# Householder steps: the norm by ScalarE's square root instead of GpSimd's power, and the sum of squares by ScalarE for every row length

## The diff under test

ScalarE forms the sum of squares in all steps and writes it straight into `prods`. A second ScalarE instruction takes the square root of four times that sum into `norm2`; it sets `norm_done`. GpSimd's power, ScalarE's quarter copy with its semaphore `sum_set`, and VectorE's own sum of squares (L884) are no longer executed. L902 no longer waits for ScalarE.

```diff
-SUMS_ON_VECTOR = N // 2
+SUMS_ON_VECTOR = N
@@ scalar
                 sums = prods[k % 2]
+                sumsq = sums[:, at_x[k % 2]:at_x[k % 2] + 1]
                 if q < SUMS_ON_VECTOR:
                     act.wait_ge(x_ready, k + 1)
-                    act.activation(junk_a[:, q:N], xrow[k % 2][:, q:N], ACT.Square, scale=2.0, accum_out=sumsq4[:, :])\
-                        .then_inc(sumsq_done, 1)
+                    act.activation(junk_a[:, q:N], xrow[k % 2][:, q:N], ACT.Square, accum_out=sumsq).then_inc(sumsq_done, 1)
+                act.wait_ge(sumsq_done, k + 1)
+                act.activation(norm2[:, :], sumsq, ACT.Sqrt, scale=4.0).then_inc(norm_done, 1)
                 if q % CUT == CUT - 1:
...
-                act.wait_ge(sumsq_done, k + 1)
-                act.activation(sums[:, at_x[k % 2]:at_x[k % 2] + 1], sumsq4[:, :], ACT.Copy, scale=0.25).then_inc(sum_set, 1)
                 if k % RESCALE == RESCALE - 1:
@@ gpsimd
-            for k in range(NSTEP):
-                pool.wait_ge(sumsq_done, k + 1)
-                pool.tensor_tensor(norm2[:, :], sumsq4[:, :], half_col[:, :], ALU.pow).then_inc(norm_done, 1)
-                if k < 4:
-                    select(k)
+            for k in range(4):
+                pool.wait_ge(norm_done, k + 1)
+                select(k)
@@ vector
                 if q >= SUMS_ON_VECTOR:
                     v.wait_ge(x_ready, k + 1)
-                    v.scalar_tensor_tensor(AU[:, q:N], x_q, 4.0, x_q, ALU.mult, ALU.mult, accum_out=sumsq4[:, :])\
+                    v.scalar_tensor_tensor(AU[:, q:N], x_q, 1.0, x_q, ALU.mult, ALU.mult, accum_out=column(sums, at_x))\
                         .then_inc(sumsq_done, 1)
...
                 v.wait_ge(hh_own, at_sign)
-                v.wait_ge(sum_set, k + 1)
```

More of the change, by code:

```diff
@@ L85, in build @@
         turned, reflected = hc[:, 4:8], [hc[:, 8:12], hc[:, 12:16]]
-        least_col, half_col = sbuf("least_col", [N, 1]), sbuf("half_col", [N, 1])
+        least_col = sbuf("least_col", [N, 1])
         junk_v, junk_a, junk_t = (sbuf(n, [N, N]) for n in ("junk_v", "junk_a", "junk_t"))
-        sumsq4, norm2 = (sbuf(n, [N, 1]) for n in ("sumsq4", "norm2"))
+        norm2 = sbuf("norm2", [N, 1])
         tails, kept = sbuf("tails", [N, 7]), sbuf("kept", [N, 7])
@@ L166, in build @@
         setup_done, setup_read = sem("setup_done"), sem("setup_read")
-        (x_ready, w_ready, sum_set, sumsq_done, norm_done, y_done, hh_own) = (sem(n) for n in
-            ("x_ready", "w_ready", "sum_set", "sumsq_done", "norm_done", "y_done", "hh_own"))
+        (x_ready, w_ready, sumsq_done, norm_done, y_done, hh_own) = (sem(n) for n in
+            ("x_ready", "w_ready", "sumsq_done", "norm_done", "y_done", "hh_own"))
         tails_set = sem("tails_set")
@@ L437, in _ @@
             pool.memset(off_diag[:, :], 1.0).then_inc(consts_set, 1)
-            for t, val in ((ones, 1.0), (nhalf, -0.5), (least_col, LEAST), (half_col, 0.5)):
+            for t, val in ((ones, 1.0), (nhalf, -0.5), (least_col, LEAST)):
                 pool.memset(t[:, :], val).then_inc(const_ready, 1)
@@ L454, in _ @@
                                    pattern=[[-1, N]], channel_multiplier=1).then_inc(const_ready, 1)
-            pool.wait_ge(const_ready, 11)
+            pool.wait_ge(const_ready, 10)
             pool.wait_ge(e_vec, 5)
@@ L827, in _ @@
             step(v.tensor_tensor(lap[:, :], lap[:, :], bank[0][:, 0:N], ALU.add))
-            v.wait_ge(const_ready, 11)
+            v.wait_ge(const_ready, 10)
             step(v.scalar_tensor_tensor(Bm, lap[:, :], 0.5, beside[:, :], ALU.mult, ALU.add))
```

## The computation

```python
deg = sum(A, 0) + sum(A, 1) - diag(A)
d = where(deg > 0, rsqrt(deg), 0)
L_norm = d[:, None] * (diag(deg) - A) * d[None, :]
_, U = eigh(L_norm)
out = einsum('nm,bmd->bnd', U, relu(einsum('mn,bnd->bmd', U.T, x) @ W1 + b1) @ W2 + b2)
```

## Where the time went without the edit

| what | value |
|---|---|
| time, median of 3 runs | 440.76 us (440.69 to 441.14) |
| profiled execution, span of its slowest core | 438.1 us (cores 436.9 to 438.1) |
| VectorE busy | 401.7 us, 92% of the span |
| Householder steps, first and last L910 | 10.2 to 279.2 us, 126 steps |
| L471 GpSimd power, 128x1 | 126 times, mean 577 ns |
| L317 ScalarE copy, 128x1 | 126 times, mean 202 ns |
| L310 ScalarE square with sum | 63 times, mean 283 ns, and 186 ns to read the sum |
| idle of VectorE just before L910 | 13.5 us, 3.8 us of it put down to L471 |

### Profiler output for the unedited kernel

One profiled execution on the slowest core, in us unless ns is written; L12 is line 12 of the kernel. 1 busy time (PEld: TensorE's weight loads), 2 busy tenths in 40 slices (PEclk: granted clock), 3 DMA queues, 4 the chain that ended last, 5 costly groups with the idle time before them and its releaser, 6 DMA issues.

```text
span 438.1 us, 6191 instructions; the slowest of 8 cores (436.9 to 438.1 us)
## 1 busy us (share of the span) xinstructions
PE 243.8 (56%) x1026; PEld 193.2 (44%) x1026; DVE 401.7 (92%) x3071; ACT 138.5 (32%) x506; POOL 88.1 (20%) x166
## 2 busy tenths in 40 slices
PE   3355565556543434544323233449787764688994
PEld 1243344444432323333222222327676664677882
DVE  5999999999998999999999999999999999995886
ACT  1333333333433322221111121164545341016344
POOL 3322222222222222222323223100000000010312
PEclk9999999999999999999999999988988888699998
DMA  6600000000000000000000000000000000000001
GB/s 157 169 1 1 1 2 0 1 1 1 1 1 2 0 1 1 1 1 1 1 1 1 1 1 1 1 0 1 1 1 0 3 0 1 2 0 1 1 1 48
DMA packets 5147, 4.47 MB, mean 10 GB/s; under 512 B 466, under 2 KB 4084, under 8 KB 5108
## 3 DMA queue, kind: packets, MB, share of 16 engines
q1 hardware_dynamic: 5108, 4.08, 3.6%
HBM read 3.56 MB, written 0.52 MB: 9 GB/s over the span
## 4 chain that ended last, share of the span: by engine, by line
DVE 68%; POOL 12%; PE 7%; issue 6%; ACT 5%; DMA 0%; DVEq 0%; POOLq 0%; ACTq 0%
POOL norm L471 11%; DVE junk_v L921 7%; DVE planes L928 7%; DVE hc L910 6%; ACT junk_a L310 4%; DVE planes L911 4%; DVE planes L862 3%; DVE terms L1139 3%; DVE hc L913 2%; DVE polys L1144 2%; DVE upd L925 2%; DVE planes L866 2%; PE bank L616 2%; DVE inv_gam L915 2%; DVE AU L884 2%
## 5 line engine op out<-in xcount | busy, mean ns | idle before, releaser
L583 PE MATMUL bank<-planes,prods 128*128 128x127 f32 (+62 forms) x252 | 86.9, 442 | 147.5 <-DVE zt L892 147.5
L583 PEld LDWEIGHTS bank<-planes,prods 128*128 128x128 f32 x252 | 63.1, 311 | 175.8 <-DVE zt L892 174.8
L471 POOL TENSOR_TENSOR norm<-sumsq,half_col 128x1 f32<-128x1 f32 x126 | 72.6, 577 | 200.8 <-ACT junk_a L310 109.2
L317 ACT ACTIVATE prods<-sumsq 128x1 f32<-128x1 f32 x126 | 25.5, 202 | 86.2 <-DVE AU L884 84.1
L616 PE MATMUL bank<-hid,WihT 128*128 128x128 f32 (+3 forms) x144 | 41.8, 450 | 11.0 <-DVE hid L1004 9.9
L310 ACT ACTIVATE junk_a<-planes 128x127 f32<-128x127 f32 (+62 forms) x63 | 17.8, 283 | 78.7 <-DVE planes L928 77.6
L910 DVE SCALAR_TENSOR_TENSOR hc<-hc,norm,prods 128x4 f32<-128x4 f32 x126 | 28.1, 223 | 13.5 <-POOL norm L471 3.8
L616 PEld LDWEIGHTS bank<-hid,WihT 128*128 128x128 f32 x144 | 31.4, 242 | 18.6 <-DVE hid L1004 11.4
L350 ACT ACTIVATE gates<-bank,b_col 128x128 f32<-128x128 f32 (+3 forms) x72 | 27.5, 426 | 26.9 <-PE bank L623 21.4
L921 DVE SCALAR_TENSOR_TENSOR junk_v<-bank,hc,planes 128x127 f32<-128x127 f32 (+62 forms) x126 | 35.7, 283 | 0.0
L866 DVE SCALAR_TENSOR_TENSOR planes<-planes,upd 128x127 f32<-128x127 f32 (+62 forms) x126 | 35.4, 281 | 0.0
(11 more groups left out here) (406 smaller groups left out, 615.2 us busy)
## 6 DMA issues: line engine op xcount, KB each, us to landing
xs<-in_x SPq DMA_DIRECT2D x2, 256.0 KB, 3.9
out<-wnat SPq DMA_DIRECT2D x4, 128.0 KB, 2.3
W_sb<-in_L_gnn_W SPq DMA_DIRECT2D x1, 192.0 KB, 3.0
Wqkv_sb<-in_L_gnn_Wqkv SPq DMA_DIRECT2D x1, 192.0 KB, 3.1
Wg_sb<-in_L_gnn_Wg SPq DMA_DIRECT2D x2, 64.0 KB
W_sb<-in_L_gnn_W SPq DMA_DIRECT2D x2, 64.0 KB, 2.2
adj_sb<-in_adj SPq DMA_DIRECT2D x1, 64.0 KB, 1.8
Wo_sb<-in_L_gnn_Wo SPq DMA_DIRECT2D x1, 64.0 KB, 2.7
```

The lines of the kernel that those rows point to most:

```text
L471: pool.tensor_tensor(norm2[:, :], sumsq4[:, :], half_col[:, :], ALU.pow).then_inc(norm_done, 1)
L583: pe.matmul(bank_y[k % 2][:, q:N], prods[k % 2][:, z:z + 1].broadcast_to([N, N]), Bm[:, q:N], start=True, stop=True)\
```

## Timing with the edit

Run time went down by 2.5%.

The changed kernel takes 430.03 us (median of five runs, four of them at 429.81 to 430.08) against 440.99 us for the kernel before in the same session: a ratio of 0.9754, 95% interval 0.974 to 0.9768, or 10.96 us less. In the changed kernel VectorE's lines have moved up: L899 was L902 (`turned`, four small columns times a sign), L907 was L910 (`images`: `turned` times the norm, plus the sums), L910 was L913 (reciprocal), L912 was L915 (`beta`), L918 was L921, L925 was L928, L860 was L862, L864 was L866; ScalarE's square is L311 and the root L313.

A forecast was written before the change was run, and what follows sets the result against it. VectorE's chain was taken to bound the Householder steps, with the norm and TensorE's y entering from outside. Gains of 0.7 + 8.8, less 0.5 for rescaling and 0.5 for the table load, gave 8.5 us: 432.3 us, range 429.0 to 435.5.

The forecast's parts named there:

- VectorE's slot for L884: Last 63 Householder steps: removing L884 lets L866, L892 and TensorE start 0.10 us sooner at 26 columns.
- until TensorE's product y ends last: Last 63 steps: an earlier norm takes 0.04 to 0.05 us before y binds; 0.14 to 0.15 us per step altogether.
- ScalarE's rescaled product: Rescaling steps: ScalarE's L320 comes behind the root, so these may give half; 0.5 us taken off.
- In long rows y is the later answer and hides the norm: First 63 steps: a norm 0.1 us sooner only lengthens the wait for y; almost nothing gained.
- reading the 0.10 us at 87 columns: At 87 columns y ends at 103.29; L915 starts 0.10 us after L913, against 0.07 us when nothing holds it.
- the fifteen shortest of the first 63 steps: Shortest of the first 63 steps, where the power ends last: about 0.05 us each, some 0.7 us in all.
- A table load, once: First step: the root's table loads once, at up to 1.28 us; 0.5 us counted as loss.
- square and copy need no second table beside the root: Strongest way to be slower, given little: no shared table, two loads per step, 323 us more, some 763 us.

## Looking back

### Why the prediction was right in its outcome, and where its steps failed

The forecast was 432.3 us (429.0 to 435.5), the measured time 430.03. **Main cause.** VectorE no longer forms the sum of squares in the last 63 steps and at the same time gets its norm sooner; those steps together became 10.27 us shorter, of the 10.96 us that the kernel gained, and 9.4 us of it are owed to these two halves. Each half alone does not do it: with the root on ScalarE and the sum still on VectorE the last 63 steps became 2.71 us shorter, with the sum on ScalarE and the power still on GpSimd 3.00 us longer.

Two instructions carry the argument: `turned` (L902; L899 in the changed kernel), four small columns times a sign, and `images` (L910; L907), which multiplies `turned` by the norm. In the kernel before, at 26 columns:

```profile
231.75 0.24 DVE L862 SCALAR_TENSOR_TENSOR planes<-planes,upd 128x27 f32<-128x27 f32 x1
...
232.17 0.59 POOL L471 TENSOR_TENSOR norm<-sumsq,half_col 128x1 f32<-128x1 f32 x1 [1.37 <-DVE AU L884]
...
232.46 0.17 DVE L902 SCALAR_TENSOR_TENSOR hc<-hc,planes 128x4 f32<-128x4 f32 x1
...
232.79 0.22 DVE L910 SCALAR_TENSOR_TENSOR hc<-hc,norm,prods 128x4 f32<-128x4 f32 x1
```

The same step in four kernels, in us from the start of the update of NQ (L862; L860 where the root is on ScalarE):

| kernel | norm ready | `turned` starts | `images` starts | last 63 steps, all together |
|---|---|---|---|---|
| before | 1.01 | 0.71 | 1.04 | 0 |
| root on ScalarE, sum on VectorE | 0.57 | 0.71 | 0.99 | -2.71 us |
| sum on ScalarE, power on GpSimd | 1.08 | 0.76 | 1.11 | +3.00 us |
| both (the change) | 0.67 | 0.61 | 0.89 | -10.27 us |

`images` starts at the later of two times: 0.035 us after the norm, or 0.28 us after `turned`. This rule gives its start to within about 0.01 us on all cores of all six kernels that ran, apart from rescaling steps, stalls (below) and steps 1 and 2 of the kernels with the root on ScalarE. Before, at 26 columns, the norm was the later by 0.05 us; taking 0.10 us from VectorE's side could gain nothing until the norm moved, and moving the norm could gain only those 0.05 us until VectorE's side moved. At 54 to 63 columns VectorE's side was already the later, by 0.07 to 0.09 us; there, too, neither half alone gained more than 0.05 us a step, and both together gained some 0.15.

Point by point:

- *In the last 63 steps VectorE's slot for L884, 0.10 us, goes, and an earlier norm takes 0.04 us more until TensorE's product y ends last: 0.14 us a step, 8.8 us, less 0.5 us for the rescaling steps.* The slot was right: the update of Bm follows that of NQ by 0.16 us where it had been 0.25. The limit was wrong: VectorE's own 0.28 us from `turned` to `images` ends the gain, not y; with the product cut to two columns, so that y came sooner, none of these steps got shorter. A step lost 0.16 us, a rescaling step 0.12 us, 9.4 us in all by this cause. The forecast had ScalarE's rescaled product end last in rescaling steps, and the trace does not bear that out: `images` follows `turned` there by 0.30 to 0.31 us, whether that product ended 0.16 or 0.08 us ahead of it.
- *In long rows y is the later answer and hides the norm.* That almost nothing would be gained there was right (steps 1 to 36: +0.15 us), the reason not. With TensorE's product cut to two columns y came 0.2 us sooner and no step got shorter by more than 0.012 us. VectorE hides both answers: `images` starts no earlier than 0.27 us after `turned`, about where the norm came anyway, and the row product (L921; L918) follows the reciprocal by 0.19 to 0.21 us whether `beta` waits for y between them or not. The step that failed is reading the 0.10 us at 87 columns from the reciprocal (L913 at 103.23) to `beta` (L915 at 103.33) as the bound; the row product started at 103.42, 0.19 us after the reciprocal, all the same:

```profile
103.42 0.31 DVE L921 SCALAR_TENSOR_TENSOR junk_v<-bank,hc,planes 128x87 f32<-128x87 f32 x1
```

- *About 0.05 us in the fifteen shortest of the first 63 steps, where the power ends last, 0.7 us.* Mis-sized: steps 37 to 62 gave 1.79 us, some 1.5 of it from this cause, growing from 0.02 to 0.15 us per step. The power ended last not in fifteen of these steps but, the rescaling steps apart, in nearly all of them: from 90 columns down `images` started 0.035 us after the norm, and its distance from `turned` grew from 0.29 us to 0.34 us at 66 columns, where VectorE by itself needs 0.28. Near the end `turned` too had waited for ScalarE (for the quarter copy, `sum_set`): at 66 columns it started 0.40 us after L892, and 0.36 us after the change; at 65, where ScalarE squares part of the row a second time ahead of the copy, 0.51 and 0.36 us. That wait was in the diff and was left out of the sum.
- *A table load, once, counted at 0.5 of at most 1.28 us.* It lay wholly on the path: the first step ended 1.14 us later, and with the table loaded at the start 0.08 us sooner than before. The Trainium skill ("ScalarE: Activation LUTs", What ACT_TABLE_LOAD costs) gives 1283 ns for a load, the same for every set, and about 2.66 us with the drain; the trace agrees with the first (1283 ns), and the run with the early load puts the loss at about 1.2 us, so the second does not show here. That square and copy need no second table beside the root was right: one load stands at the root in 126 steps.
- *Not in the forecast:* stalls of VectorE that lengthened a step by 0.15 to 0.35 us, at the same step on all 8 cores, and moved with the program. Six are gone (steps 50, 57, 106, 112, 118, 124; 1.5 us by comparison with their neighbours), two are new (23 and 38; 0.5 us): 1.0 us of the gain, owed to no step of the argument.

Together: 1.5 + 9.4 + 1.0 us gained, 1.14 us lost in the first step and some 0.25 us in the next three, and about 0.3 us gained elsewhere, make the 10.8 us by which the last row update comes sooner. The forecast of 8.5 us fell 2.5 us short of the 10.96. That it came so close is in part luck: the gains of VectorE and of the stalls were put too low, the table load too low as well, and these errors partly met.

### What to carry to other kernels

Where two answers meet at one instruction, write down when each arrives. Shortening the later one gains at most the time by which it comes after the other, and two changes that each give little or even lose can give much together. A wait that the trace shows at an instruction is not yet the bound: the next instruction may have to wait as long for something else, so follow the gap to the end of the step before you count it. The square root was a new function for ScalarE in this part of the kernel and brought a table load onto the path; one 128x1 root put where ScalarE idles took those 1.2 us off it.

### What the runs showed of the hardware

**VectorE's own turn-round.** From the start of `turned` (128x4, 0.16 to 0.17 us long) to the start of `images` (128x4, 0.22 us), which needs its result, 0.27 to 0.28 us passed when nothing else was late, and 0.30 to 0.31 us in the rescaling steps, where the kernel has one more wait ahead of `images`. After the norm `images` started 0.035 us later, and 0.10 us later in the rescaling steps.

**Stalls that move with the program.** One of the kernel before (step 106) and one of the changed kernel (step 38), timelines:

```profile
242.17 0.08 DVE L898 DVE_READ_ACCUMULATOR dxs<-planes 128x1 f32 x1
242.52 0.17 DVE L902 SCALAR_TENSOR_TENSOR hc<-hc,planes 128x4 f32<-128x4 f32 x1 [0.27 <-DVE dxs L898]
```
```profile
99.42 0.16 DVE L899 SCALAR_TENSOR_TENSOR hc<-hc,planes 128x4 f32<-128x4 f32 x1
...
100.04 0.22 DVE L907 SCALAR_TENSOR_TENSOR hc<-hc,norm,prods 128x4 f32<-128x4 f32 x1 [0.46 <-DVE hc L899]
```

VectorE idles although what it waits for is done. With the root on ScalarE and the sum left on VectorE for the last 63 steps, the first 62 steps hold the same VectorE instructions as those of the changed kernel; that kernel has the stall at step 38 and not those at 50 and 57. With the sum on ScalarE and the power on GpSimd it has those at 50 and 57, as the kernel before. On every core each of the eight stalls begins 0.9 to 1.5 us ahead of an 8 KB packet of the instruction queue. From the stall at step 50 to that at 57, and from 106 to 112, to 118 and to 124, the trace has 128 VectorE instructions each time, waits included, and from 57 to 106 eight times as many. That points to the loading of VectorE's program; but most such packets have no stall ahead of them, and no run changed the loading, so the cause is not shown.

**GpSimd and VectorE side by side.** GpSimd's first `affine_select`s now start with the norm, beside L896 and L899. Its three on `adjT` took 294 to 419 ns (median 416) where they had taken 287, and steps 1 to 3 are 0.07 to 0.11 us longer. In steps 1 and 2 the select started 0.02 us after L896 and took 0.42 us, and L899 behind L896 took 0.24 us where it takes 0.16; in step 3 the select started 0.04 us before L896 and took its usual 0.29 us, and L896 took 0.39 us where it takes 0.28. The Trainium skill ("SBUF — State Buffer", SBUF: two separate sides) says that a VectorE instruction with two SBUF inputs and a GpSimd instruction that reads SBUF exclude each other at a shared pair of ports; the trace agrees in these three steps, as L896 has two such inputs (`planes` twice) and the one that started second got longer. It does not show it for every pair: in the kernel before L910 started 0.07 to 0.14 us into a select, and neither took longer.
